# A two-layer graph attention kernel: twenty warm-up matmuls in place of fifteen

**Trace summary.** One profiled execution on the slowest core, in us unless ns is written; L12 is line 12 of the kernel. 1 busy time (PEld: TensorE's weight loads), 2 busy tenths in 40 slices (PEclk: granted clock), 3 DMA queues, 4 the chain that ended last, 5 costly groups with the idle time before them and its releaser, 6 DMA issues.

```text
span 121.6 us, 1699 instructions; the slowest of 8 cores (119.4 to 121.6 us)
## 1 busy us (share of the span) xinstructions
PE 110.0 (90%) x594; PEld 98.6 (81%) x594; DVE 87.3 (72%) x224; ACT 66.2 (54%) x139; POOL 9.9 (8%) x28
## 2 busy tenths in 40 slices
PE   6499999999999999999999999999999999999100
PEld 6467888999889888999888889999887889997000
DVE  1196308967998489498895685466779997699981
ACT  5044129574323716984556416099454457789990
POOL 3000000000000120000020011000200203420310
PEclk9976999999999999999999999999999999999965
DMA  4699799994000002400340000000000000030306
GB/s 41 206 278 301 143 299 349 341 299 99 3 0 0 5 0 71 188 0 3 75 184 5 0 0 0 0 0 0 5 0 0 0 3 0 0 129 0 129 28 230
DMA packets 4327, 10.38 MB, mean 85 GB/s; under 512 B 608, under 2 KB 2272, under 8 KB 4320
## 3 DMA queue, kind: packets, MB, share of 16 engines
q1 hardware_dynamic: 4320, 10.29, 28.0%
HBM read 8.72 MB, written 1.57 MB: 85 GB/s over the span
## 4 chain that ended last, share of the span: by engine, by line
PE 82%; DVE 9%; DMA 4%; issue 2%; ACT 1%; SPq 0%; DVEq 0%
PE tile L362 16%; PE tile L363 16%; PE tile L364 16%; PE tile L375 6%; PE c_bank L375 6%; PE u_bank L364 5%; PE u_bank L363 5%; PE u_bank L362 5%; DMA x_in<-x_feat_dram 4%; PE tile L499 2%; PE c_bank L488 2%; PE c_bank L483 2%; PE c_bank L481 2%; DVE residual L1014 2%; DVE z L1006 2%
## 5 line engine op out<-in xcount | busy, mean ns | idle before, releaser
L614 ACT ACTIVATE m_hi<-tile 128x512 fp32r<-128x512 f32 x21 | 12.4, 595 | 24.0 <-PE tile L364 19.1
L363 PE MATMUL tile<-ht_lo,w_hi 128*128 128x512 f32 x54 | 21.2, 393 | 0.0
L362 PE MATMUL tile<-ht_hi,w_hi 128*128 128x512 f32 x54 | 21.2, 393 | 0.0
L364 PE MATMUL tile<-ht_hi,w_lo 128*128 128x512 f32 x54 | 21.1, 391 | 0.0
L899 DVE TENSOR_TENSOR m_lo<-tile,m_hi 128x512 fp32r<-128x512 f32 x21 | 14.1, 682 | 6.6 <-ACT m_hi L614 6.6
L362 PE MATMUL tile<-w_hi,ht_hi 128*128 128x384 f32 x48 | 16.3, 339 | 0.0
L363 PE MATMUL tile<-w_lo,ht_hi 128*128 128x384 f32 x48 | 16.2, 338 | 0.0
L364 PE MATMUL tile<-w_hi,ht_lo 128*128 128x384 f32 x48 | 16.2, 337 | 0.0
L362 PE MATMUL u_bank<-m_hi,ht_hi 128*128 128x256 f32 x48 | 13.9, 290 | 0.0
L364 PE MATMUL u_bank<-m_hi,ht_lo 128*128 128x256 f32 x48 | 13.6, 283 | 0.0
L363 PE MATMUL u_bank<-m_lo,ht_hi 128*128 128x256 f32 x48 | 13.6, 283 | 0.0
(11 more groups left out here) (105 smaller groups left out, 219.2 us busy)
## 6 DMA issues: line engine op xcount, KB each, us to landing
residual<-x_tok_dram SPq DMA_DIRECT2D x2, 768.0 KB, 4.3
residual<-w_feat_dram SPq DMA_DIRECT2D x2, 576.0 KB, 15.9
out_dram<-residual SPq DMA_DIRECT2D x3, 384.0 KB, 2.3
adj<-adj_pair_dram SPq DMA_DIRECT2D x2, 512.0 KB, 12.9
z<-w_feat_dram SPq DMA_DIRECT2D x5, 192.0 KB, 5.6
x_in<-x_feat_dram SPq DMA_DIRECT2D x3, 256.0 KB, 4.9
x_in<-x_feat_dram SPq DMA_DIRECT2D x1, 768.0 KB, 13.7
hlin<-w_feat_dram SPq DMA_DIRECT2D x1, 576.0 KB, 8.8
```

Source lines behind the costliest of these rows:

```text
L362: nc.tensor.matmul(dst, lhs_hi, rhs_hi, start=first, stop=False)
L363: nc.tensor.matmul(dst, lhs_hi, rhs_lo, start=False, stop=False)
L364: return nc.tensor.matmul(dst, lhs_lo, rhs_hi, start=False, stop=last)
L614: nc.scalar.activation(m_hi[:, t % HC, t // HC, :], place(key)[:], ACT.Copy)\
```

**Starting point.**

- time, median of 3 runs: 123.46 us (123.02 to 124.18)
- time of the profiled execution: 123.43 us
- its span, slowest core (core 2): 121.6 us
- spans of cores 0 to 7: 119.7, 119.5, 121.6, 119.6, 119.7, 119.4, 120.7, 120.8 us
- TensorE busy, core 2: 110.0 us, 90% of the span
- VectorE, ScalarE busy, core 2: 87.3, 66.2 us
- TensorE granted clock, core 2, 8 to 10 us: 0.50
- TensorE granted clock, core 2, 11 to 12 us: 1.00
- TensorE idle between 3 and 6 us, cores 0 to 7: 0, 1.06, 1.47, 1.04, 1.24, 0.30, 0.87, 1.18 us

**Task.**

```python
h = x
for l in range(2):
    m_left = jnp.einsum('bsh,oh->bso', h, W_left[l])
    m_right = jnp.einsum('bsh,oh->bso', h, W_right[l])
    u_left = jnp.einsum('bih,bjh->bij', h, m_left) / temper
    u_right = jnp.einsum('bih,bjh->bij', h, m_right) / temper
    u = u_left * adj_tri + u_left * diag_mask + u_right * jnp.swapaxes(adj_tri, 1, 2)
    delta_exp_u = jnp.exp(u) * adj
    attention = delta_exp_u / (jnp.sum(delta_exp_u, axis=2, keepdims=True) + 1e-10)
    h_lin = jnp.einsum('bsh,oh->bso', h, W_lin[l]) + b_lin[l]
    ctx = jnp.matmul(attention, h_lin)
    h = jax.nn.relu(_layer_norm(ctx, ln_a[l], ln_b[l]))
return _layernorm(x + h, axis=-1)
```

**Patch.** The constant goes from 15 to 20; the loop that uses it is unchanged.

```diff
 TILE_BANKS = 3
 C_BANKS = 3
-WARM_UP = 15
+WARM_UP = 20
 WARM_VALUES = (1.6666, -0.6667)
```

**Estimate beforehand.** TensorE was taken to bound the kernel from 7 us on, the first transfers before that. The sum: 121.6 - 1.5 = 120.1 us span, plus 1.8 gives 121.9, put slightly higher at 122.1 us; range 121.4 to 123.5.

**Effect.** Faster: a run takes 0.8% less time than it did.

With twenty warm-ups the kernel takes 122.42 us (median of 15 runs, 122.05 to 123.56) against 123.38 us for the kernel before beside it (15 runs). The ratio is 0.992, with a 95% interval of 0.990 to 0.995: 0.8% faster.

What follows compares the result with a forecast made beforehand.

Steps and rivals of the forecast that it cites:

- the slow matmuls on the slowest core are the cost: Core 2, until about 11 us: matmuls at 1.2 GHz; core 4 kept its clock and ends 1.9 us sooner.
- about a dozen slow matmuls lose 2.4 us, and waits for transfers hide part of it: Core 2, early matmuls: starts 0.43 us apart against 0.23 lose 2.4 us, partly within transfer waits; core 4 ends 1.9 us sooner.
- the idle 1.66 us behind the warm-ups let the clock fall: Core 2, after 4.5 us: TensorE idles 1.66 us; with 0.55 us of that gap left, the clock should hold.
- 1.1 us for five more warm-ups: TensorE before the first projection: five more at 0.22 us add 1.1 us, until about 5.65 us.
- 0.4 us stays on a core with early data: Core 0: first projection moves from 4.67 to about 5.8 us; a 0.64 us weight wait leaves only about 0.4 us.
- 1.8 us between span and time: Whole kernel: 1.8 us added to the predicted span of 120.1 us, giving 121.9 us.
- the clock falls as before and the delay stays (124.5 us): First projection: clock falls despite the shorter gap or later, 1.1 us not absorbed; about 124.5 us; slower by over 1%: 0.06.

**Why the prediction was right in its direction and range, and where its steps missed.**

**What the change does.** Five more warm-up matmuls take 0.96 us off (123.38 to 122.42 us, ratio 0.992, interval 0.990 to 0.995), because they keep TensorE at work until its clock has risen, or until shortly before, and so no core runs a long stretch of the first projection at 1.2 GHz any more. With fifteen, three of the eight profiled cores had matmuls of 512 columns that took 0.63 us and started 0.43 us apart, seven or eight of them each; with twenty, six of eight had none, and two had two or three. The slowest core's span fell from 121.5 us (median of 30 executions, beside the experiments) to 120.1 (median of 15).

That it is TensorE's work, not the later start, was shown by a run of its own: with fifteen warm-ups and TensorE held idle until 5.9 us the kernel took 1.002 times the time before, with six of eight cores slow. With thirty warm-ups no core was slow, and the ratio was 0.992. With none every core was slow, and the ratio was 1.002. What was not separated is whether the five more help by making the work longer or by making the idle time behind it shorter. The same fifteen started 0.6 us later, about halved the idle time (from 0.88 us a core in the mean to 0.47); two of eight cores were slow, and the ratio was 1.002.

The Trainium skill's page "TensorE: Matmul & The Clock Gate", in the section "What's actually happening", says that "the default state is throttled, and activity releases the throttle". The trace agrees: with no warm-ups the first projection is slow on all eight cores from its first matmul. The same page of the Trainium skill, in the section "Wait — 56ns, not 53.3ns?", gives 426.7 ns between the starts of two matmuls of 512 columns at the low clock and 215.7 at the high one. Here the first agrees (0.43 us), and the second was 0.23 us, by which the sums here go.

**Right: the slow matmuls on the slowest core are the cost.** The prediction took the difference between the slowest core (121.6 us) and a core that kept its clock (119.7 us) as what could be won. All but one core of the profiled execution after lie at 119.5 to 119.8 us.

**Mis-sized: about a dozen slow matmuls lose 2.4 us, and waits for transfers hide part of it.** On core 2 there were eight, which lost 1.55 us. The projection of that core also started 0.24 us later than that of core 4. Together with 0.05 us of small differences that is 1.84 us at 12.40 us, and the spans lie 1.9 us apart, so nothing was hidden. The prediction used the 1.9 us, and so this error does not enter its sum.

**Right for core 2, wrong as the pattern for all: the idle 1.66 us behind the warm-ups let the clock fall.** On core 2 the clock had risen during the warm-ups and fell to 0.50 behind that idle time. With TensorE held idle two cores did the same, behind 1.38 and 1.41 us. But on cores 6 and 7 of the kernel before the clock had not risen when the fifteen ended; their matmuls were slow from the start of the projection until 9.2 and 9.5 us. The length of the gap does not sort the cores: 1.24 us idle and no slow matmul on core 4, 0.87 us idle and seven slow matmuls on core 6. Nor does the length of the warm-ups: on cores 1 and 3 they took 3.57 us as on cores 6 and 7, and the projection was fast. The moment at which the clock rises differs from core to core and from execution to execution. With twenty warm-ups these took from 3.93 us (core 4, the last ones fast) to 4.63 us (cores 0 and 3, all slow); on core 0 the clock rose at about 7 us, where with fifteen, in another execution, it had risen by 5.2 us. Fifteen end at 4.5 to 4.8 us, and on five of the eight cores all of them ran at the low clock. What decides the moment stays open.

**Mis-sized: 1.1 us for five more warm-ups.** The twenty ended at 5.12 to 5.82 us, and not all at 5.65. On core 0, where all ran slowly, they took 1.06 us more than the fifteen; on core 2, where the last ones ran at the high clock, 0.63 us more.

**Mis-sized: 0.4 us stays on a core with early data.** On core 0 next to nothing stayed: its first projection started 0.95 us later, its first matmul into `c_bank` 0.10 us later (8.45 us against 8.35), and its span was 119.6 us against 119.7. A wait for weights of 0.64 us and smaller gaps ahead of it took the delay up. With thirty warm-ups the limit shows: two cores started the first projection at 7.12 us and ended at 120.3 and 120.6 us, two started it at 6.18 and ended at 119.7 and 120.0.

**The failed term of the sum: 1.8 us between span and time.** The slowest span was put at 120.1 us, and the median over 15 executions is 120.1 us. That they meet is in part luck: it came from 121.6 - 1.9 + 0.4 us, where the 0.4 us of an early core did not show, and what sets the slowest of eight cores in the executions without a profile is not known. The prediction then added the 1.8 us of one profiled execution, giving 121.9 us, and a little for a core that might still be slow, giving 122.1. Over the 15 executions the time lies 2.51 us above the slowest span in the median (1.82 to 2.77); between the two medians, 120.1 and 122.42, lie 2.32 us. So this term is 0.5 us short, and with the little that was added the forecast is 0.3 us short. The kernel before had a distance of 2.32 us in the median of 30 executions (1.74 to 2.96), but beside the experiments, where it took 124.00 us; beside the twenty only its profiled execution shows one, 1.8 us. So whether the distance was too short for both kernels, or grew with the change, stays open. The chances stood at 0.50 for faster by over 1% and at 0.44 for within 1%; the measured 0.8% lies in the second.

**What did not come about: the clock falls as before and the delay stays (124.5 us).** In no execution with twenty did a core pass 120.8 us. In the profiled one the slowest core was slow for another reason: its TensorE stood idle for 1.09 us at 8 us, as a block of weights landed late, and that core took 120.8 us.

**What to carry to other kernels.**

Count a warm-up's worth by the slowest core of many executions: fifteen matmuls left nearly half of the cores at or under 120.5 us, and yet the time was that of no warm-ups at all, as one slow core in eight decides. Choose its length so that on no core a long row of slow matmuls is left, and check by the time from one matmul's start to the next. In the profiled executions two or three slow matmuls, on two cores with twenty, cost nothing, and seven cost 1.1 us. Too long was cheaper here than too short: ten more than twenty cost nothing measurable in the time (0.992 with twenty and with thirty), though the slowest span grew from 120.1 to 120.8 us, and five too few cost 0.8%. When a span is to become a time, take the distance between them from several executions, not from one.

**What the runs showed of the hardware that was not expected.**

The granted clock in the profile can miss a stretch at the low clock. TensorE of core 7 of the kernel before in stretches (columns: stretch, its length, busy time and matmuls, granted clock, share of the DMA engines, GB/s):

```profile
6.00:7.00 1.00, 1.00 (x4) 1.00 0.93 268
7.00:8.00 1.00, 1.00 (x4) 1.00 0.98 288
8.00:9.00 1.00, 1.00 (x3) 1.00 0.95 299
```

and of core 2:

```profile
8.00:9.00 1.00, 1.00 (x4) 0.50 0.91 281
9.00:10.00 1.00, 1.00 (x4) 0.50 0.96 289
```

Both start one matmul of 512 columns each 0.43 us, and 512 / 0.43 us is 1.2 GHz. On core 2 the clock reads 0.50, on core 7 it reads 1.00. What differs is that core 2's clock had been high before; core 7's had not, and the column reads 1.00 from the start of the span on every core. The kernel without warm-ups bears this out: on its core 1 the matmuls were slow until 12.2 us, and the column read 1.00 all the while. So here a low clock at the start of the program is seen in the matmuls' durations alone. The page "TensorE: Matmul & The Clock Gate" of the Trainium skill warns, in the section "Seeing it yourself", that trace events of the clock gate have been unreliable on trn2; the two cores above agree.

The distance between the slowest span and the time differs between these kernels, and why stays open. Without warm-ups it was 1.74 to 1.83 us in ten executions; with fifteen it reached from 1.74 to 2.96 us in thirty. So none and fifteen gave the same time within the noise (ratio 1.002, 0.999 to 1.005), although the slowest span was 0.45 us longer without them. No view of the profile shows what lies in that distance.
